# Attention: the causal mask added by VectorE, with the maximum, in place of a product on TensorE

**Profiler page.** The page is one execution under the profiler, slowest core; times in us unless marked ns, Lnnn a source line. Parts: engine busy times, 40 slices in busy tenths (PEclk is TensorE's granted clock), DMA queues, the critical chain, the costliest instruction groups (busy, mean ns, idle before and its releaser), DMA issues. The chain is left out here.

```text
span 1687.7 us, 28494 instructions
## 1 busy us (share of the span) xinstructions
PE 1517.6 (90%) x9034; PEld 1262.0 (75%) x9034; DVE 1233.2 (73%) x2760; ACT 987.4 (59%) x2436; POOL 387.2 (23%) x323
## 2 busy tenths in 40 slices
PE   7772679999999999999999999999999999997880
PEld 4651468888888788888878888888888888875760
DVE  6523877878787778787878787787778787877424
ACT  2220366676767667667666767676767667652220
POOL 1685221120205020202050202021302112000782
PEclk9796789999999999999999999999999999998795
DMA  9787200000000000000000000000000000008878
GB/s 318 203 211 162 103 4 4 3 3 3 3 8 7 5 4 6 0 6 3 11 2 7 1 6 3 3 7 7 4 5 4 3 3 0 1 7 293 228 177 227
DMA packets 85758, 86.87 MB, mean 51 GB/s; under 512 B 8480, under 2 KB 83360, under 8 KB 85408
## 3 DMA queue, kind: packets, MB, share of 16 engines
q1 hardware_dynamic: 73376, 67.87, 12.6%
q0 software_dynamic: 12288, 17.83, 5.8%
HBM read 56.82 MB, written 28.87 MB: 51 GB/s over the span
## 5 line engine op out<-in xcount | busy, mean ns | idle before, releaser
L1173 PE MATMUL at_o<-at_pt,at_vv 128*128 128x512 f32 (+3 forms) x1920 | 508.4, 382 | 4.7 <-DVE at_pt L1295 3.9
L1295 DVE TENSOR_TENSOR at_pt<-at_t,at_pt 128x512 fp32r<-128x512 f32 (+3 forms) x640 | 379.8, 606 | 140.2 <-ACT at_pt L1060 138.0
L1146 PE MATMUL at_s<-at_kt,at_qt 128*128 128x512 f32 (+3 forms) x1920 | 469.9, 372 | 12.7 <-ACT at_prob L1053 7.7
L1053 ACT ACTIVATE at_prob<-at_s,at_neg_max 128x512 f32<-128x512 f32 (+3 forms) x640 | 397.0, 627 | 133.2 <-DVE at_neg_max L1277 116.1
L1060 ACT ACTIVATE at_pt<-at_t 128x512 fp32r<-128x512 f32 (+3 forms) x640 | 334.1, 536 | 203.0 <-PE at_t L1160 198.6
L1272 DVE TENSOR_REDUCE at_row_max<-at_s 128x1 f32<-128x512 f32 (+2 forms) x576 | 340.1, 617 | 49.1 <-PE at_s L1146 36.7
L1146 PEld LDWEIGHTS at_s<-at_kt,at_qt 128*128 128x128 f32 x1920 | 324.9, 190 | 59.5 <-ACT at_prob L1053 15.0
L1173 PEld LDWEIGHTS at_o<-at_pt,at_vv 128*128 128x128 f32 x1920 | 313.6, 190 | 42.7 <-DVE at_pt L1295 6.6
L1002 POOL TENSOR_TENSOR at_swapped<-at_swapped,at_sin 128x512 f32<-128x512 f32 x80 | 106.4, 1330 | 1027.7 <-ACT at_swapped L1030 1027.7
L1160 PE MATMUL at_t<-ident,at_prob 128*128 128x128 f32 x2176 | 321.2, 273 | 0.7 <-ACT at_prob L1053 0.7
L1160 PEld LDWEIGHTS at_t<-ident,at_prob 128*128 128x128 f32 x2176 | 261.8, 141 | 53.0 <-DVE x L1309 2.5
(11 more groups left out here) (150 smaller groups left out, 1274.7 us busy)
## 6 DMA issues: line engine op xcount, KB each, us to landing
ffn_wgu<-in_L_ffn_w_gate_up_dram SPq DMA_DIRECT2D x16, 1024.0 KB, 6.6
ffn_acc_dram<-zeros SPq DMA_DIRECT2D x6, 2176.0 KB, 17.7
ffn_acc<-ffn_acc_dram SPq DMA_DIRECT2D x24, 512.0 KB, 8.7
ffn_wd<-in_L_ffn_w_down_dram SPq DMA_DIRECT2D x16, 512.0 KB, 8.4
ffn_row_dram<-ffn_xn SPq DMA_DIRECT2D x8, 512.0 KB, 7.7
x<-in_L_attn_x_dram SPq DMA_DIRECT2D x4, 512.0 KB, 5.9
at_wq_raw<-in_L_attn_w_aq_dram SPq DMA_DIRECT2D x16, 128.0 KB, 2.1
at_wo_raw<-in_L_attn_w_ao_dram SPq DMA_DIRECT2D x16, 128.0 KB, 2.0
```

The costliest lines, as they stand in the source:

```text
L1053: nc.scalar.activation(prob[(a // NB) % 2][:, a % NB, k0:k1], score_bank(a, ch)[:, 0:k1 - k0], ACT.Exp, bias=neg_max[:, a % STATS:a % STAT ...
L1146: ins = pe.matmul(out, qt[:, qi, a * P:(a + 1) * P], kt[:, ki, k0:k1], start=m == 0, stop=m == 2 and ch < i)
L1173: ins = pe.matmul(o_bank[:, c0:], vv[:, vi, j, :], pt[:, slot, pi, c0:], start=m == 0 and j == 0, stop=m == 2 and j == NB * (i + 1) - 1)
L1295: dve.tensor_tensor(pt[:, slot, 1, c0:], t_bank[bank_of(kind, (what, which))][:, c0:], pt[:, slot, 0, c0:].bitcast(F32), ALU.subtract).the ...
```

**Timings so far.**

- time, median of 3 runs: 1694.15 us (1689.74 to 1694.48)
- profiled execution, its own time: 1689.47 us
- its span: 1687.7 us
- TensorE busy: 1517.6 us (90%)
- VectorE busy: 1233.2 us (73%)
- ScalarE busy: 987.4 us (59%)
- maximum of a chunk, L1272, x576: 340.1 us busy, 617 ns mean
- exponential, L1053, x640: 397.0 us busy, 133.2 us idle before, 116.1 of it for L1277
- mask product, L1150, x256: 229 ns median

**Computes.**

```python
q = _rope(jnp.einsum('bim,ghmd->bghid', x, w_aq))
k = _rope(jnp.einsum('bim,gmd->bgid', x, w_ak))
v = jnp.einsum('bim,gmd->bgid', x, w_av)
s = jnp.einsum('bghid,bgjd->bghij', q * qk_mult, k * qk_mult)
mask = (i < j).astype(s.dtype)
s = s - jnp.asarray(1e30, dtype=s.dtype) * mask
p = jax.nn.softmax(s, axis=-1)
o = jnp.einsum('bghij,bgjd->bghid', p, v)
r = jnp.einsum('bghid,ghdm->bim', o, w_ao)
...
x = x + _L0_attn_ref(_layernorm(x, axis=-1), ...)
```

**Patch.** VectorE adds the mask to the last 128 columns of a row tile's scores, in place in PSUM, and takes their maximum in the same instruction. The maximum of the rest of the last chunk is an instruction of its own, and its result and the combined one's are parts of the final maximum. Only row tile 0, which is 128 columns wide, keeps the product on TensorE. The triangle is the same bf16 tile. The order of steps on every engine stays.

```diff
--- before.py
+++ after.py
@@ -722,6 +722,7 @@
 CHUNKS = NB * BLOCKS * (BLOCKS + 1) // 2
 ITEMS = CHUNKS
 ADDS = 2 * BLOCKS
+PARTS = CHUNKS + NB * BLOCKS - 2
 SLOTS = 3
 ROWS = NB * BLOCKS
 
@@ -876,7 +877,7 @@
         wkv = sb("wkv", [P, 2, MC, D], F32R)
         wo_raw = sb("wo_raw", [P, M], F32)
         wo = sb("wo", [P, 2, M], F32R)
-        row_max = sb("row_max", [P, STATS, BLOCKS], F32)
+        row_max = sb("row_max", [P, STATS, BLOCKS + 1], F32)
         neg_max = sb("neg_max", [P, STATS], F32)
         row_sum = sb("row_sum", [P, STATS, BLOCKS], F32)
         inv_sum = sb("inv_sum", [P, ROWS], F32)
@@ -1144,11 +1145,10 @@
                         out = score_bank(a, ch)[:, 0:width]
                         for m, (qi, ki) in enumerate(PAIRS):
                             ins = pe.matmul(out, qt[:, qi, a * P:(a + 1) * P], kt[:, ki, k0:k1],
-                                            start=m == 0, stop=m == 2 and ch < i)
-                        if ch == i:
-
-                            ins = pe.matmul(score_bank(a, ch)[:, width - P:width], c["ident16"][:, :], c["future"][:, :],
-                                            start=False, stop=True)
+                                            start=m == 0, stop=m == 2 and a > 0)
+                        if a == 0:
+
+                            ins = pe.matmul(out, c["ident16"][:, :], c["future"][:, :], start=False, stop=True)
                         ins.then_inc(s_banked, 1)
                     elif what == "T":
                         i, j = which
@@ -1268,13 +1268,20 @@
                         k0, k1 = chunk_cols(a, ch)
                         width = k1 - k0
                         dve.wait_ge(s_banked, (hh + nxt) * CHUNKS + chunk_no(a, ch) + 1)
-                        out = row_max[:, st, ch:ch + 1] if n > 1 else neg_max[:, st:st + 1]
-                        ins = dve.tensor_reduce(out, score_bank(a, ch)[:, 0:width], AX, ALU.max, negate=n == 1)
-                        ins.then_inc(max_part if n > 1 else max_ready, 1)
-                        if n > 1 and ch == n - 1:
-
-                            dve.wait_ge(max_part, (hh + nxt) * (CHUNKS - NB) + chunk_no(a, 0) - NB + n)
-                            dve.tensor_reduce(neg_max[:, st:st + 1], row_max[:, st, 0:n], AX, ALU.max, negate=True)\
+                        if a == 0:
+                            dve.tensor_reduce(neg_max[:, st:st + 1], score_bank(a, ch)[:, 0:width], AX, ALU.max, negate=True)\
+                               .then_inc(max_ready, 1)
+                            continue
+                        seen = width - P if ch == n - 1 else width
+                        dve.tensor_reduce(row_max[:, st, ch:ch + 1], score_bank(a, ch)[:, 0:seen], AX, ALU.max).then_inc(max_part, 1)
+                        if ch == n - 1:
+                            last = score_bank(a, ch)[:, seen:width]
+                            parts = n + 1
+                            dve.tensor_tensor_reduce(last, last, c["future"][:, :], 1.0, -3e38, ALU.add, ALU.max,
+                                                     row_max[:, st, parts - 1:parts]).then_inc(max_part, 1)
+
+                            dve.wait_ge(max_part, (hh + nxt) * PARTS + chunk_no(a, 0) + n + a - 1)
+                            dve.tensor_reduce(neg_max[:, st:st + 1], row_max[:, st, 0:parts], AX, ALU.max, negate=True)\
                                .then_inc(max_ready, 1)
                     elif what == "N":
                         i, = which
```

**Outcome.** Change in run time: +0.98%.

The changed kernel takes 1708.04 us (1705.58 to 1712.61), against 1692.84 us for the kernel before in the same comparison. The ratio is 1.0098, with a 95% interval of 1.0077 to 1.012. That is inside the range given and on the side given. The profiled execution took 1710.67 us, its span 1708.9 us.

A forecast was written before the change was run, and what follows sets the result against it. The prediction took TensorE to bound the attention stretch, busy 1247.90 of 1266 us. From 1694 us it took off 11 for removed mask products and added 16 for exposed VectorE delay: 1699 us, between 1684 and 1716 us.

The forecast's parts named there:

- the side given: Whole kernel: slower by over 0.3%, chance 0.50; within 0.3% had 0.28, faster by over 0.3% had 0.22.
- Slower, with TensorE bound and the way to the exponential lengthened: Attention stretch: TensorE busy 1247.90 of 1266 us; VectorE's added work lies between a tile's last scores and its exponentials.
- 84% was forecast: VectorE in the attention stretch: busy share goes from 80% to about 84%, which as a sum fits beside TensorE.
- The other way considered: Attention stretch: VectorE's 250 us of waits swallow the added 0.15 us, leaving 1684 us; faster by over 0.3% had 0.22.
- 45 ns each, 11 us in all: TensorE: 240 mask products removed at 0.045 us each, so 11 us come off, all on the path.
- theory 1: Follow-up estimate from the changed kernel's trace: a removed mask product is worth 126 ns, 30 us for all 240.
- 0.15 us a tile, 43 us of work, 16 us exposed: VectorE: 240 x 0.15 plus 48 first-block final maxima x 0.155 is 43 us; 16 us of delay exposed.
- About half of the 12 later tiles expose it, about 1 us a head: Later row tiles: about half expose 0.15 to 0.25 us each through exponential waits, 16 us in all.
- Minus 11 plus 16: Whole kernel: TensorE's saving of 11 us and VectorE's exposed delay of 16 us, summed from 1694 to 1699 us.

**Why the side was right, and where the sum was wrong.**

**The main cause.** The kernel became 15.2 us slower because of row tiles 1 to 3 of each head. With those three put back and the change kept in the other twelve it took 1693.89 us, ratio 1.0001 to the kernel before; with the change in those three alone it took 1705.78 us, 12.1 us more than the kernel before in that comparison. There the change replaces one VectorE instruction a tile by four (maximum of the rest, combined add and maximum, read of the accumulator, final maximum), 0.3 us more a tile. They stand where one head ends and the next begins, and three things that TensorE needs there queue behind them on VectorE: the low part of the old head's output, the maximum for the exponential ahead of the new head's first transposes, and the low part of these transposes. VectorE finishes tile 3 at 0.15 us behind the head's start instead of 0.60 us ahead of it, and the first product with the values comes 3.79 us into the head instead of 3.06. With the change in those three tiles alone, TensorE's time up to these three places grew by 288, 160 and 375 ns a head, 0.82 of the 1.08 us that all growing places have. No run changed the order of VectorE's work, so what another order would win back is open.

**Slower, with TensorE bound and the way to the exponential lengthened: right.** VectorE had the time in sum. It is busy 1038 of 1266 us in the attention stretch, 82% where 84% was forecast, and yet TensorE waits. The other way considered, that VectorE's own waits swallow the added time and only TensorE's saving stays, at 1684 us (1694 less 11 is 1683), didn't hold in the later tiles either: with 192 of the 240 products gone there and tiles 1 to 3 as before, the kernel gained nothing.

**The product: "45 ns each, 11 us in all": mis-sized.** I read the gap from a mask product's start to the next start, 0.03 to 0.06 us. But the gap behind the start isn't the price: most of it shows only one product later. A step is one group of TensorE's products, from its first start to the start of the next group. In the changed kernel's trace the step with the product before scores or value products is 43 ns shorter and the step behind it 85 ns, 128 ns in all; before transposes it was 60 to 75 ns. With the products gone and VectorE's work as before, the kernel took 1678.53 us, 14.5 us less. In the profiled execution of that kernel the steps save 24 us and 7 us are given back in new waits. No run shows 126 ns for each product, or 30 us in all, as theory 1 had it: the steps of this one show 102 ns a product. A row in the kernel before would have warned: twelve transposes of 128 columns in 1.48 us, with a last one of 0.27 us, are 0.11 us each, not 0.045:

```profile
973.80 1.48 PE L1160 MATMUL at_t<-ident,at_prob 128*128 128x128 f32 x12
```

**VectorE's price: "0.15 us a tile, 43 us of work, 16 us exposed": the work nearly right, its effect mis-sized.** The work is 0.13 us in a later tile and 0.3 us in the first three, 35.5 us more busy time in all. With both the product and the combined operation in every tile the kernel was 22.7 us slower than before. With maxima over zeros instead, for which nothing waits, it was 12.7 us slower, and those fell 0.2 us a head short of the added work in the first three tiles. So over half of this price is VectorE's time; how much of the rest is the longer way to a tile's own exponential isn't shown.

**"About half of the 12 later tiles expose it, about 1 us a head": the wrong place.** The later twelve come out about even: alone they cost 0.9 us, less than the times can tell from nothing. They lose as much as their removed products save, 1.3 us of growing steps (groups of TensorE's products, each up to the start of the next) against 1.2 us of shrinking ones in a head. The first scores of tile 13, where I had seen TensorE idle 0.48 us for an exponential, wait longer in the changed kernel:

```profile
1002.09 0.96 PE L1147 MATMUL at_s<-at_kt,at_qt 128*128 128x512 f32 x3 [0.68 <-ACT at_prob L1054]
```

That wait grew, as forecast, but it is where the saving of the products went and not a loss on top of it. The three tiles that do cost were in the forecast only as extra work, 0.15 and 0.155 us each, with no wait of TensorE put down for them.

**"Minus 11 plus 16": the terms don't add up.** The products' side alone was -14.5 us and VectorE's alone +22.7 us, 8.2 us together, where the change measured 15.2 us. The difference of 7 us is about the uncertainty of the three times, but TensorE's waits show where it comes from: up to the second chunk of tile 9's scores its time grew by 1 ns with the products gone, by nothing with the product and the combined operation, and by 114 ns with the change. Time taken off TensorE is partly waited away: of the 1.53 us a head that the steps save with the products gone alone, 0.46 us come back, 65 ns of them ahead of tile 13, where TensorE stands idle 0.48 us for an exponential in the kernel before. I added a saving on one engine to a delay on another as if both lay on one path. That the forecast of 1699 us was near 1708 is in part luck: the first two errors have opposite signs.

**What to carry to other kernels.**

Before work is moved from a full engine to a half-full one, find the places where the second engine's queue is in front of the first one's next input, above all at the seam between two rounds of a loop. The share of busy time (80% to 82% here) says nothing of them. Make the change there and elsewhere in two separate runs; here 3 of 16 tiles alone brought 12.1 of the 15.2 us. And price a short product from the spacing of a row of equal products (0.11 us here, where the removed products saved 102 ns each), not from the gap behind its start (0.03 to 0.06 us).

**What the runs showed of the hardware that was not expected.**

- A bf16 product of 128 columns between fp32 products costs 128 ns when score or value products follow (weight loads of 190 ns) and 60 to 75 ns when transposes follow (141 ns). At 256 columns the first kind costs no more, the second 53 ns more. In the kernel before, the scores' and value products, which all have the longer load, follow each other at 113 ns with 128 columns, at 119 with 256 and at 175 with 384. Why the two kinds differ is not shown: no run changed the load alone.
- The combined add and maximum is two instructions, 290 and 142 ns, but with its neighbours' overlap it makes the way to the final maximum only 0.13 us longer.
